# Expert weights in sixteen loads over sixteen steps, the last six blocks turned after the counts and copied by VectorE, no idle products

**Profile.** How to read it: one execution, slowest core, us unless ns; L and a number is a source line. 1 busy time by engine, 2 the same in 40 slices (tenths; PEclk the granted TensorE clock), 3 DMA queues, 4 the chain that set the end, 5 groups by cost and what they waited for, 6 DMA issues and landing times. The chain is left out here.

```text
span 366.1 us, 13531 instructions
## 1 busy us (share of the span) xinstructions
PE 310.1 (85%) x4507; PEld 261.7 (71%) x4507; DVE 264.3 (72%) x882; ACT 231.0 (63%) x713; POOL 210.1 (57%) x359
## 2 busy tenths in 40 slices
PE   0497758999999999999999997766599999999990
PEld 0375547878878787878878785655457989899980
DVE  3665544878798999999899998648426777777750
ACT  1364655899999999898989986456214443434430
POOL 6425807577777868777787866536201445444442
PEclk9999996999999999999999999699559999999997
DMA  5983996556657475665748562000220222222200
GB/s 115 199 175 70 298 259 105 108 92 112 110 91 129 77 129 95 114 109 95 127 76 136 86 114 36 8 19 25 84 51 19 64 69 57 60 74 60 72 24 0
DMA packets 85810, 34.24 MB, mean 94 GB/s; under 512 B 70088, under 2 KB 81754, under 8 KB 85744
## 3 DMA queue, kind: packets, MB, share of 16 engines
q1 hardware_dynamic: 81600, 28.50, 40.5%
q0 software_dynamic: 2272, 4.33, 4.7%
q10 hardware_dynamic: 1872, 0.54, 0.7%
HBM read 28.41 MB, written 5.41 MB: 92 GB/s over the span
## 5 line engine op out<-in xcount | busy, mean ns | idle before, releaser
L450 POOL TENSOR_TENSOR bias_m<-bias_in,halfmask 128x1024 f32<-128x1024 f32 x32 | 75.5, 2360 | 6.8 <-DMA bias_in<-in_fside_Bx16xSxS_dram 6.8
L474 POOL DMA_INDIRECT out_dram<-ffn_tiles,tile_in x39 | 38.0, 974 | 63.1 <-DVE ffn_tiles L1010 60.6
L1116 PE MATMUL scoreT_ps<-ident,score 128*128 128x128 f32 x256 | 51.4, 294 | 0.5 <-issue 0.4
L1118 PE MATMUL scoreT_ps<-maxT,pick 128*128 128x128 bf16 x256 | 49.1, 229 | 0.0
L779 DVE SCALAR_TENSOR_TENSOR score<-bias_m,score_ps 128x1024 f32<-128x1024 f32 x32 | 39.1, 1220 | 10.1 <-POOL bias_m L450 9.8
L1312 PE MATMUL bank<-w2T,ffn_tiles 128*128 x312 | 45.2, 288 | 0.0
L428 POOL DMA_INDIRECT routed_rows<-row_out,dest x32 | 33.1, 1034 | 18.8 <-issue 17.3
L1116 PEld LDWEIGHTS scoreT_ps<-ident,score 128*128 128x128 f32 x256 | 38.5, 151 | 5.1 <-issue 0.7
L1312 PEld LDWEIGHTS bank<-w2T,ffn_tiles 128*128 128x128 f32 x312 | 37.7, 191 | 2.7
L650 ACT CAST ffn_tiles<-bank 128x128 f16<-128x128 f32 x39 | 10.3, 266 | 45.4 <-PE bank L1286 45.3
L802 DVE TENSOR_REDUCE negmax<-score 128x16 f32<-128x1024 f32 x32 | 38.7, 1209 | 0.1
(11 more groups left out here) (218 smaller groups left out, 924.4 us busy)
## 6 DMA issues: line engine op xcount, KB each, us to landing
bias_in<-in_fside_Bx16xSxS_dram SPq DMA_DIRECT2D x64, 256.0 KB, 4.6
tile_in<-routed_rows SPq DMA_DIRECT2D x39, 68.0 KB, 1.8
ctx_in<-in_ctx_dram SPq DMA_DIRECT2D x32, 64.0 KB, 4.2
w2raw<-in_L_ffn_W_dram SPq DMA_DIRECT2D x1, 2048.0 KB, 16.7
out_dram<-ffn_tiles,tile_in POOLq DMA_INDIRECT x39
routed_rows<-row_out,dest POOLq DMA_INDIRECT x32, 3.8
routed_rows<-filler SPq DMA_DIRECT2D x5, 68.0 KB, 1.8
routed_rows<-filler ACTq DMA_DIRECT2D x4, 68.0 KB, 1.7
```

Source lines behind the costliest of these rows:

```text
L450: nc.gpsimd.tensor_tensor(bias_m[:, b], bias_in[:, b], halfmask[:, :].rearrange("p (a s) -> p a s", a=1).to_broadcast([P, H, T]), ALU.add) ...
L474: nc.gpsimd.indirect_dma_start(out=out_rows, out_offset=bass.IndirectOffsetOnAxis(ap=tile_in[:, buf, W_ID:W_ID + 1].bitcast(U32), axis=0), ...
L1116: mm(o, score[:, b, 2 * r:2 * r + 2, :].rearrange("p h s -> p (h s)"), ident[:], is_transpose=True, start=True, stop=False, skip_group_che ...
L1118: last = mm(o, pick[:, r, :], maxT[:, b], start=False, stop=True, skip_group_check=True)
```

**Old kernel.**

| what | value |
|---|---|
| the profiled execution's own time | 367.92 us |
| its span in the trace | 366.1 us |
| TensorE busy | 310.1 us (85%) |
| VectorE, ScalarE, GpSimd busy | 264.3, 231.0, 210.1 us |
| mean granted TensorE clock | 0.952 |
| HBM traffic over the span | 92 GB/s |
| landing time of a bias load (median) | 4.6 us |

**Task.**

```python
q, k, v = heads(layernorm(x) @ Wq.T + bq), heads(ctx @ Wk.T + bk), heads(ctx @ Wv.T + bv)
scores = einsum('bhtd,bhsd->bhts', q, k) * scale + attn_mask
scores = where(pad, -inf, scores) + bias + bias          # bias: 64 x 16 x 64 x 64
x = x + tanh(g_x) * (merge(softmax(scores) @ v) @ Wo.T + bo)
xf = layernorm(x).reshape(-1, 128)
expert = argmax(xf @ Wr.T + br)                          # one of 8, per token
h = relu(einsum('td,efd->etf', xf, W1) + b1)             # W1: 8 x 512 x 128
y = einsum('etf,edf->etd', h, W2) + b2                   # W2: 8 x 128 x 512
x = x + tanh(g_f) * y[expert, token]
```

**Change tried.**

- The weights are loaded as sixteen loads of 256 KB, one behind each of the bias loads of blocks 6 to 21 in the same queue (W1's eight first, then W2's).
- The order of turning is all of W1, then W2; ten blocks (14 before) are turned within steps 34 to 39, none in steps 40 and 41, where the counts and the table are made. ScalarE copies those ten.
- The last six blocks, all of W2, are turned between the loops, and VectorE copies them.
- The four idle products, and ScalarE's wait for the table, are gone.
- From step 32 on VectorE divides by the softmax sums and takes the maxima before it reads the sums of later stages, as in the other steps.

```diff
-    W_LOOP = 2 * NE - 2
-    WARM = 4
+    W_LOOP = NE + 2
 ...
         def weights_of(n):
-            first = NP + 2
-            steps = NP + LAST - first
-            return range(W_LOOP * (n - first) // steps, W_LOOP * (n + 1 - first) // steps) if n >= first else ()
+            ends = (0, 0, 2, 4, 6, 8, 9, 10, 10, 10)
+            return range(ends[n - NP - 1], ends[n - NP]) if n > NP else ()
         def weights(w):
-            return w % 2, w // 2
+            return w // NE, w % NE
         def lows_of(w):
-            return (w + 1) // 2
+            return max(0, min(w, NE))
 ...
-            sp.dma_start(w1raw[:, :, :], W1.rearrange("e (c f) d -> f (e c) d", f=P)).then_inc(s("ld_ew"), 16)
-            sp.dma_start(w2raw[:, :, :].rearrange("p (e c) f -> p e (c f)", e=NE),
-                         W2.rearrange("e d f -> d e f")).then_inc(s("ld_ew"), 16)
+            def load_expert(w):
+                layer, e = weights(w)
+                dst = (w1raw, w2raw)[layer][:, e * FC:(e + 1) * FC]
+                if layer == 0:
+                    sp.dma_start(dst, W1[e].rearrange("(c f) d -> f c d", f=P)).then_inc(s("ld_ew"), 16)
+                else:
+                    sp.dma_start(dst.rearrange("p c f -> p (c f)"), W2[e]).then_inc(s("ld_ew"), 16)
             for p in range(VB, NP):
                 load_bias(p, p % 2)
                 if p + 2 < NP:
                     load_context(p + 2, (p + 2) % VB)
+                if 0 <= p - 6 < 2 * NE:
+                    load_expert(p - 6)
 ...
# ScalarE, behind the steps
-            for w in range(W_LOOP, 2 * NE):
-                keep_weights(w)
-            act.wait_ge(s("table_set"), 2)
 ...
# VectorE, in a step
-                if n < NP:
-                    normalise_and_maximum()
-                    read_sums()
-                else:
-                    read_sums()
-                    normalise_and_maximum()
+                normalise_and_maximum()
+                read_sums()
 ...
# VectorE, behind the steps
+            def keep_weights(w):
+                dve.wait_ge(s("ewT_done"), w + 1)
+                layer, e = weights(w)
+                if w == W_LOOP:
+                    dve.wait_ge(s("ew_hi"), W_LOOP)
+                v.tensor_copy(w2T[:, e * F:(e + 1) * F], weight_bank(w)).then_inc(s("ew_hi"), 1)
 ...
-            split_weights(W_LOOP)
+            keep_weights(W_LOOP)
+            keep_weights(W_LOOP + 1)
             dve.wait_ge(s("b1sel_done"), 1)
             v.tensor_copy(b1sel[:].rearrange("p c k -> p (c k)"), b6[:, 0:FC * NT]).then_inc(s("b1sel_set"), 1)
-            split_weights(W_LOOP + 1)
+            for w in range(W_LOOP + 2, 2 * NE):
+                keep_weights(w)
 ...
# TensorE, behind the steps
+            turn_weights(W_LOOP)
             pe.wait_ge(s("tile_cols"), 2)
 ...
             tr(b5[0:NE, 0:P], tile_onehot[:], ident[:]).then_inc(s("tile_onehotT"), 1)
-            turn_weights(W_LOOP)
+            turn_weights(W_LOOP + 1)
+            turn_weights(W_LOOP + 2)
             pe.wait_ge(s("onehotT_set"), 1)
 ...
             last.then_inc(s("b1sel_done"), 1)
-            turn_weights(W_LOOP + 1)
+            for w in range(W_LOOP + 3, 2 * NE):
+                turn_weights(w)
 ...
-            for _ in range(WARM):
-                mm(b4[:, :], ident[:], w1raw[:, 0:FC, :].rearrange("p c d -> p (c d)"), start=True, stop=True)
```

More of the change, by code:

```diff
@@ L1215, in turn_weights @@
                 if w == 0:
-                    pe.wait_ge(s("ld_ew"), 32)
+                    pe.wait_ge(s("ld_ew"), 16 * 2 * NE)
                     pe.wait_ge(s("score_set"), NP)
```

**Forecast.** It took TensorE to bound both loops, the change acting early and between them: about 5.5 plus 5 us, summed as 10.5 off 367.9, giving 357.4 (361.3 by the median); predicted 359 us, range 354 to 364.5.

**After the run.** Faster: a run takes 4.5% less time than it did.

The kernel after took 352.99 us (median of 4 runs, 351.88 to 354.35) where the kernel before took 369.83 us (median of 4, the three runs above and one more): a ratio of 0.955, 95% interval 0.946 to 0.964. Measured once more, beside other runs of the kernel before (368.26 us), it took 354.13 us: 0.963, interval 0.955 to 0.971. Ratios leave out the runs in the chip's slower state (one of 359.91 us with the idle products put back, one of 372.68 with the two whole loads later, one of 370.42 of the kernel before), and so does the median given for the first of them; the other medians would change by 0.2 us at most. The profiled execution took 352.51 us, with a span of 350.8 us against 366.1.

A forecast was written before the change was run, and what follows sets the result against it.

The forecast's parts named there:

- VectorE's order: From step 32 on, VectorE divides and takes maxima before reading later sums; taken as worth nothing.
- the part between the loops: Between the loops: table starts some 4 us earlier without blocks in those steps; second loop begins about 5 us earlier.
- the early stall: Early first loop: TensorE waits 5.1 us for context behind the weights; removal gives 5 us, about 5.5 with the clock.
- The strongest way to the other side: First loop: sixteen loads delay each step's bias, 1 us a step, 16 us, time 377; slower given 0.03.
- The idle products hold the first tile: Before the second loop: first tile ready near 269.15, idle products hold TensorE from 269.75 to 275.14 us.
- four more blocks to turn: Between the loops: TensorE turns four more blocks, about 1.06 us each while the clock is at half.
- The steady turning may bring the clock up: Start of second loop: turning may raise the clock as the idle products did; if not, first tiles lose 2 us.
- The sum: Whole kernel: 367.9 less 10.5 is 357.4 us by the profiled run, 361.3 by the median; forecast said 359.

**Why the direction was right and the size was not.**

The measured gain has two main causes. **The larger is the loading:** with the sixteen loads alone the kernel took 359.24 us where the kernel before took 367.17, 7.9 us and about half of the gain of 14 to 17 us. In the kernel before block 4's bias stood in the queue behind the 4 MB of weights, and the step from block 3 to block 4 took 12.65 us; without them it took 5.83 to 7.42. **The second lies between the loops:** from the counting product to the first tile's turn it took 18.09 us before and 11.63 after. Of these 6.5 us, 4.0 come with no blocks being turned in the two steps that make the counts (tried alone in the kernel before: 14.08 us, and 363.72 us in all against 367.17), and 2.4 with the idle products gone (put back alone into the kernel after: 14.05 us). These two runs differ by 0.03 us there, though one has four more blocks to turn between the loops and VectorE copying them: while the idle products stood, that cost nothing. VectorE's new order gave 0.8 us more, and the second loop lost 0.5.

Lines of the kernel before on which these rest: GpSimd, which masks block 4's bias, waited for the bias to land; and ScalarE issued the four stores that fill the unused ends until 261.99 us, and only then made, at 262.03, the copy that VectorE waited for.

```profile
55.35 2.35 POOL L450 TENSOR_TENSOR bias_m<-bias_in,halfmask 128x1024 f32<-128x1024 f32 x1 [6.78 <-DMA bias_in<-in_fside_Bx16xSxS_dram]
...
258.34 2.61 ACTq L626 DMA_DIRECT2D routed_rows<-filler  x3
...
261.65 0.34 ACTq L626 DMA_DIRECT2D routed_rows<-filler  x1
```

The forecast was 359 us, 354 to 364.5; the kernel took 352.99 us, and 354.13 when measured again. Three terms of its sum were too small: VectorE's order, put at nothing, gave 0.8 us in every trace that has it; the part between the loops, put at 5 us, gave 6.0; the early stall, put at 5.5 from TensorE's wait, gave 6.0 in one trace of the kernel after and 7.4 in the other. Then the forecast was set above its own sum. Point by point:

- *Without whole loads in the queue the early stall should go, 5 us, and about 5.5 with the clock.* The mechanism was right, the term too small. The 5.5 came from TensorE's wait of 5.1 us for a context block, but the step as a whole waited for something else in the same queue: VectorE sat idle 6.77 us for block 4's masked bias, and GpSimd 6.78 us for the bias to land. In the first trace of the kernel after, block 4's scores came 6.83 us earlier and block 6's 7.41; in the second 5.45 and 6.02. Up to 1.4 us of this is the clock that a run gets and not the loading: without the stall the step from block 3 to block 4 took 5.83 or 5.84 us in the three traces with a granted clock of 1.00 from 45 to 50 us, and 7.24 to 7.42 in the three with 0.66. So what the stall cost in that step is 5.2 to 6.8 us (12.65 less these); the longest wait is its upper end. Another 0.6 us of the 7.41 lies in blocks 4 to 6, which took 12.33 us in the trace of the kernel before and 11.71 in the other trace with the early stall, so it is not shown to be the loading's. Placing the two whole loads later, behind block 8's bias, only moved the stall to block 9 (6.76 us for the bias) and left the time at 368.26 us, equal to the kernel before.
- The Trainium skill, "DMA: Bandwidth & Descriptors", section "Queues, rings and completion order", says that each DMA engine consumes the descriptors of one queue in ring order. By that rule a bias load is fetched behind the 4 MB ahead of it, wherever they stand in the queue; the traces agree, with GpSimd's wait of 6.78 us at block 4, and of 6.76 us at block 9 where the two loads were moved.
- *The strongest way to the other side: the loads delay the bias in each of their steps, 16 us in all.* It did not happen. From block 6 to block 16 the scores took 63.98 us with the loads among them and 63.99 without, at a DMA share of up to 0.95; the median landing of a bias load in that part of the loop went from 4.6 to 4.7 us.
- *Between the loops the second loop begins about 5 us earlier, with up to 2 us lost in the first tiles.* The start is 6.46 us earlier, and the second loop 0.47 us longer: 6.0 net, and the same in the second trace. The wait was read rightly (VectorE behind ScalarE's copy, that behind the issue of the fills, as the lines above show). About half of what was missing at the start is the table's: the forecast released VectorE from the wait for ScalarE's copy, but left the product that the table needs where it stood, 2.10 us behind the counts; with no blocks turned ahead of it, it came 1.15 us behind them, so the table's product moved from 8.01 to 3.26 us behind the counts, 4.75 us and not 4. The rest lies in the blocks, copies and normalisation behind it, which the forecast counted at 8 us and which took 7.4.
- *The idle products hold the first tile, which is ready, from 269.75 to 275.14.* They did: the same stood in the run with no blocks in the counting steps, where the tile was ready at 264.18 us and turned at 268.89. What the forecast then set against it, four more blocks to turn, also held: with those blocks and their copies in the place of the idle products, putting the products back costs 2.4 us at the start of the second loop and not the 3.9 us that they take.
- *The steady turning may bring the clock up.* It did only in part: in the first 4.8 us of the second loop the granted clock was 0.75, where the kernel before, behind its idle products, had 1.00. The price was 0.47 us, less than the 2 us allowed. The Trainium skill, "TensorE: Matmul & The Clock Gate", section "Part 1: The HAM clock gate (the "warmup" mystery)", says that "the default state is throttled, and activity releases the throttle"; the trace of the kernel before agrees, with 0.50 from 260 to 270 us, ahead of the idle products (TensorE was busy 1.17 of the first 5 us of it), and 1.00 from 275 us on, behind them.
- *The new order on VectorE is worth nothing.* Wrong by at least 0.8 us: block 31's scores follow block 30's after 6.35 us instead of 7.16, and after 7.13 when the old order is put back; over all traces it is 6.34 to 6.36 with the new order and 7.13 to 7.16 with the old. The rest of the first loop's drain, from block 31 to the counts, is not shown to be the order's: it was 1.1 us shorter in the first trace of the kernel after and 0.1 in the second.
- *The sum, 357.4 by the profiled run and 361.3 by the median.* The gain was summed to 10.5 us and was 15.3 in the first trace: 1.9 short for the early stall, 1.9 short in the drain (0.8 of it the order), 1.0 short between the loops and in the second loop. In the second trace of the same kernel it was 12.9: 0.5, 0.9 and 1.0 short. So the 2.4 us between the two traces are no error of a term; the clock differs there between two runs of one kernel. On top of it the forecast was drawn up to 359 by a median of three runs (371.82 us); the kernel before had medians of 369.83, 367.17 and 368.26 us in the later measurements, nearer to its profiled run (367.92).

**What to carry to other kernels.**

A large load with time to spare should not stand whole in the queue that feeds a pipeline: cut it to pieces that fit beside one step's loads (here 256 KB beside 576), and spread them over the steps. Moving it whole only moves the stall. To size a stall, read every engine's wait in that step and take the longest as the upper end, not the wait of the busiest engine: here the longest was 6.8 us, and its removal gave 5.2 to 6.8; and in a serial stretch between two loops, look at what stands in each in-order queue ahead of the one operation that the rest waits for.

**What the runs showed of the hardware.**

- A DMA share of 0.94 to 0.95 over 10 us delayed nothing here: ten steps of the first loop took 63.98 us with the weight loads among them and 63.99 without, and a bias load landed in 4.7 us (median).
- In two runs of the kernel after, TensorE was busy 4.84 and 4.87 of the 5 us from 45 to 50 us, at a granted clock of 1.00 in one and 0.66 in the other; the step there took 5.83 and 7.24 us.
- In the stretch from block 31's scores to the counts, where TensorE is busy about two thirds of the time, its granted clock differed from run to run of the same kernel (0.83, 0.96, 1.00 in three parts of it, then 0.69, 0.89, 0.86) and the stretch with it (25.45 and 26.48 us); over all kernels it went from 23.70 us near full clock to 27.89 us at 0.57 to 0.92. Effects of 1 us in such a stretch can't be read from one trace each.
- The four idle products put back ahead of the second loop took 3.9 us and shortened that loop by 0.5 us: without them the clock came up in the loop itself (0.75 in its first 4.8 us, 1.00 from 270 us on in the first trace).
